# Raw rows through TensorE with centred weights, the reciprocal root applied later, and a new order

## What was changed

For A1, A3 and F3 (LATE) the transpose takes x itself as soon as the residual has been added, and no longer waits for the normalised rows. The means are taken off on the weights' side, once: a matrix `centre` (identity minus 1/128) is multiplied with the context (A1) and with w3 (F3), and the query weights of A3 get their row mean subtracted. The reciprocal root multiplies later: in the scale of the exponentials and on the negated maxima (A1, A3); in F3 on the logits, which go to SBUF, on the gate and on the final scale. The bias matmul of F3 moves into the setup. Waits that an engine has already made for the same or a higher count are left out on all engines, small carrier instructions (`sem_inc`) on VectorE go, some waits swap places, and ORDER is new throughout.

```diff
+LATE = ("A1", "A3", "F3")
...
+            def new(semaphore, count):
+                if seen.get(semaphore.name, 0) >= count:
+                    return False
+                seen[semaphore.name] = count
+                return True
             def full(stage, t=None):
                 bank = banks[FILLS[stage]]
-                eng.wait_ge(bank.full, bank.order[stage, t])
+                if new(bank.full, bank.order[stage, t]):
+                    eng.wait_ge(bank.full, bank.order[stage, t])
...
             def turn_x(k, t):
-                wait("xh_ready", NTH[k + ".norm", t])
+                if k in LATE:
+                    drained(BLOCKS[BLOCKS.index(k) - 1] + ".out", t)
+                else:
+                    wait("xh_ready", NTH[k + ".norm", t])
...
-                    last = pe.transpose(bank.tile[:, 0:P], xh[:, t, :], ident)
+                    last = pe.transpose(bank.tile[:, 0:P], x[:, t, :] if k in LATE else xh[:, t, :], ident)
...
+            def context_mid():
...
+                filled(mm(bank.tile[:, 0:CTX], centre[:, :], ctxT[:, :]), bank)
+            def w3_mid_():
...
+                mm(bank.tile[:, 0:F3_COLS], centre[:, :], W["w3"])
+                filled(mm(bank.tile[:, 2 * P:2 * P + PROJ + NL3], ones[:, :], w3_bias[:, :]), bank)
...
             def f3_all(t):
                 drained("F3.xT", t)
-                drained("w3sim")
                 bank = free("F3.all", t)
-                mm(bank.tile[:, 0:F3_COLS], xT[:, t, :], W["w3"], stop=False)
-                filled(mm(bank.tile[:, 0:PROJ + NL3], ones[:, :], w3_bias[:, :], start=False), bank)
+                drained("w3mid")
+                filled(mm(bank.tile[:, 0:F3_COLS], xT[:, t, :], w3_mid[:, :]), bank)
...
             def maxima(k, q, t):
...
                 if q not in SUBTRACTED[k]:
+                    if k in LATE:
+                        n = link(last)
+                        yield
+                        wait("rstd_ready", NTH[k + ".rstd", t])
+                        after(n)
+                        last = dve.tensor_scalar(mx[:, t, heads], mx[:, t, heads], rstd[:, t:t + 1], None, ALU.mult)
                     inc(last, "max_" + k)
...
                     last = act.activation(p[:, h, :], bank.tile[:, h * CTX:(h + 1) * CTX], Exp, bias=mx[:, t, head],
-                                          accum_out=rs[:, t, head])
+                                          scale=scale, accum_out=rs[:, t, head])
...
+            def f3_logits(t):
+                bank = full("F3.all", t)
+                wait("rstd_ready", NTH["F3.rstd", t])
+                drained("w3mid")
+                inc(dve.scalar_tensor_tensor(out=lg[:, t, :], in0=bank.tile[:, 0:PROJ + NL3], scalar=rstd[:, t:t + 1],
+                                             in1=w3_rows[:, :], op0=ALU.mult, op1=ALU.add), "logits_ready")
...
             def f3_scale(t):
                 wait("expsum_F3", t)
-                scale_done["F3", t] = link(dve.reciprocal(sc[:, t, 3:4], sc[:, t, 1:2]))
+                n = link(dve.reciprocal(sc[:, t, 7:8], sc[:, t, 1:2]))
+                yield
+                after(n)
+                scale_done["F3", t] = link(dve.tensor_scalar(sc[:, t, 3:4], sc[:, t, 7:8], rstd[:, t:t + 1], None, ALU.mult))
```

More of the change, by code:

```diff
@@ L95 @@
[L95 to L104, removed]
@@ L135 @@
[L135 to L139, removed]
+cT g.picks d.cstats d.cstats d.cstats g.ctx d.ctx d.centre A0.stats:0 v0 A0.stats:0 A0.stats:1 c.cT A0.stats:0
@@ new lines @@
+F0.h3:0 A0.res:1 c.ctc d.t0 k2 F0.h2:0 d.t2 F0.logits:0 F0.h1:0 F0.pick:0 F0.pick:0 F0.h3:0 F0.pick:0 F0.exp:0 d.sim2
+F0.h2:0 F0.pick:0 F0.stats:1 F0.pickT:0 F0.stats:1 F0.h0:0 F0.stats:1 F0.cpick:0 F0.rstd:1 v2 F0.h0:0 c.v2 F0.norm:1
+F0.k0:0 F0.k2:0 g.v2q0 F0.r0:0 F0.xT:1 F0.h1:0 g.v2q1 F0.r0:0 F0.k1:0 F0.k3:0 c.k2 F0.r1:0 F0.out:0 F0.cxT:1 F0.o0:0
+g.k2q0 F0.r2:0 F0.r1:0 F0.logits:1 c.temp d.t0 F0.r2:0 F0.o0:0 g.k2q1 F0.scale:0 F0.r3:0 F0.o1:0 g.units F0.o1:0
+F0.scale:0 F0.pick:1 F0.r3:0 F0.o2:0 F0.pick:1 g.k2q2 F0.o2:0 d.t2 F0.exp:1 F0.o3:0 g.v2q2 F0.pick:1 F0.o3:0 F0.h1:1
@@ new lines @@
+F0.res:0 F0.h2:1 d.t0 d.wq3 F0.h1:1 F0.pick:1 A1.stats:0 F0.h3:1 F0.scale:1 A1.stats:0 simnorm F0.h2:1 d.simd F0.h0:1
+g.simn F0.pickT:1 F0.h0:1 F0.cpick:1 F0.h3:1 g.v2q3 d.simn F0.k2:1 F0.k1:1 d.t1 g.k2q3 F0.r2:1 F0.k3:1 F0.k0:1 F0.r3:1
+A1.xT:0 w2a F0.r0:1 F0.r3:1 F0.r0:1 w2a A1.stats:0 F0.r1:1 A1.rstd:0 F0.out:1 c.w2a F0.o0:1 F0.r1:1 F0.o0:1 F0.r2:1
+d.biases F0.o1:1 A1.cxT:0 F0.o1:1 A1.s:0 F0.o2:1 A1.max:0 F0.scale:1 F0.o2:1 A1.max:0 d.simn d.simn A1.exp:0 F0.o3:1
+d.simn F0.o3:1 A1.pT:0 F0.res:1 A1.cpT:0 A1.scale:0 A1.stats:1 A1.xT:1 A1.out:0 d.simn A1.cxT:1 w2c A1.stats:1
@@ L140 @@
+A3.cb:1 F3.rstd:0 F3.all:0 F3.late:0 A3.ob:1 F3.q:0 A3.ob:1 F3.square:0 A3.cc:1 F3.downT:0 F3.floor:0 F3.pick:0
+F3.rn:0 F3.pick:0 F3.pick:0 F3.pick:0 F3.base:0 F3.exp:0 A3.oc:1 F3.cdownT:0 A3.res:1 F3.stats:1 F3.xT:1 F3.scale:0
+F3.stats:1 F3.cxT:1 F3.stats:1 F3.all:1 F3.rstd:1 F3.out:0 F3.late:1 F3.q:1 F3.pick:1 F3.square:1 F3.pick:1 F3.pick:1
+F3.scale:0 F3.pick:1 F3.base:1 F3.downT:1 F3.floor:1 F3.res:0 F3.cdownT:1 F3.rn:1 F3.out:1 F3.exp:1 F3.scale:1
+F3.scale:1 F3.res:1
 """.split()
@@ L173 @@
     NORMED_VECTOR |= counted(*(f"{k}.n{q}" for q in NORMED_BY_VECTOR))
+VECTOR_LAST = {(k, t): max(ORDER.index((f"{k}.n{q}", t)) for q in NORMED_BY_VECTOR)
+               > max(ORDER.index((f"{k}.n{q}", t)) for q in NORMED_BY_POOL) for k in SUBTRACTED for t in range(TILES)}
 TANH_F2 = counted("F2.t0", "F2.t1", "F2.t2")
@@ L344, in free @@
                 bank = banks[FILLS[stage]]
-                if bank.order[stage, t] > 1:
+                if new(bank.drained, bank.order[stage, t] - 1):
                     eng.wait_ge(bank.drained, bank.order[stage, t] - 1)
@@ L350, in drained @@
                 bank = banks[FILLS[stage]]
-                eng.wait_ge(bank.drained, bank.order[stage, t])
+                if new(bank.drained, bank.order[stage, t]):
+                    eng.wait_ge(bank.drained, bank.order[stage, t])
             def wait(name, n=0):
-                eng.wait_ge(events[name], n + 1)
-            return full, free, drained, wait
+                if new(events[name], n + 1):
+                    eng.wait_ge(events[name], n + 1)
+            return full, free, drained, wait, new
         def inc(ins, name):
@@ L381, in _ @@
         def _(sp):
-            full, free, drained, wait = helpers(sp)
+            full, free, drained, wait, new = helpers(sp)
             sp.dma_start(ctx[:, :], ctx_in).then_inc(s_c_loaded, 16)
@@ L396, in _ @@
         def _(pe):
-            full, free, drained, wait = helpers(pe)
+            full, free, drained, wait, new = helpers(pe)
             def filled(ins, bank):
@@ L416, in warm @@
             def warm(stage, t):
-                pe.wait_ge(s_ones, 1)
+                if new(s_ones, 1):
+                    pe.wait_ge(s_ones, 1)
                 adds = stage not in FILLS
@@ L428, in cT @@
             def cT():
-                pe.wait_ge(loaded["base"], 16)
+                if new(loaded["base"], 16):
+                    pe.wait_ge(loaded["base"], 16)
                 wait("ctx_norm")
@@ L449, in fold @@
                 drained("k0" if what == "a" else "v0")
-                pe.wait_ge(loaded[w], 16)
+                if new(loaded[w], 16):
+                    pe.wait_ge(loaded[w], 16)
                 bank = free(f"{what}{q}")
@@ L463, in context @@
             def context(k, w):
-                pe.wait_ge(loaded["att23"], 16)
-                pe.wait_ge(s_ct_loaded, 16)
+                if new(loaded["att23"], 16):
+                    pe.wait_ge(loaded["att23"], 16)
+                if new(s_ct_loaded, 16):
+                    pe.wait_ge(s_ct_loaded, 16)
                 bank = free(k)
@@ L472, in fold_keys @@
                 wait("spread_k3", SPREAD[f"g.k3q{q}", None])
+                wait("wq3_centred")
                 bank = free(f"f3q{q}")
-                filled(mm(bank.tile[:, 0:SB], W["wq3T"],
+                filled(mm(bank.tile[:, 0:SB], wq3_mid[:, :],
                           spread["k3"][:, q * HB:(q + 1) * HB, :].rearrange("p h c -> p (h c)")), bank)
@@ L535, in scores @@
                 if k == "A0":
+                    drained("A0.xT", t)
                     drained(f"a{q}")
-                    drained("A0.xT", t)
+                    free(stage, t)
                     wait("mask_ready")
-                    pe.wait_ge(s_ones, 2)
-                    free(stage, t)
+                    if new(s_ones, 2):
+                        pe.wait_ge(s_ones, 2)
                     mm(bank.tile[:, 0:SB], xT[:, t, :], A0[:, q * SB:(q + 1) * SB], stop=False)
@@ L559, in turn_probs @@
                 hi = CUTS[GROUPS[group][1] - 1][1]
-                for q in range((hi - 1) // SB + 1):
-                    if q in NORMED_BY_POOL:
-                        wait(f"normed_{k}_pool", NORMED_POOL[f"{k}.n{q}", t])
-                    else:
```

(125 more changed lines are left out.)

188 lines of the change are left out of this document (113 added, 75 removed), and 2 rows, old and new, of the table BANK_FILLS.

## What the kernel has to compute

```python
# x (4, 512, 128), ctx (4, 77, 128), mask (4, 77); layer i = 0..3; LN without gain, eps 1e-5
x = x + tanh(g_xattn[i]) * attention_i(LN(x), ctx)
x = x + tanh(g_ffn[i])   * feedforward_i(LN(x))
# A0: 16 heads of 64, masked, plus a silu feed-forward beside it
# F0: top-1 of 8 experts, relu          # A1: softmax(LN(x) @ ctx.T) @ ctx
# F1: ternary weights, rows quantised   # A2: 16 heads of 8 with biases
# F2: 16 experts, top 2 groups, top 4   # A3: 16 heads of 8
# F3: h @ W.T + softmax weight of the best of 4 low-rank experts * up(down(h)),
#     the expert picked by cosine similarity of a 32-wide projection
```

## Where the time went without the edit

| | |
|---|---|
| median of 3 runs | 132.09 us (131.95 to 133.04) |
| the profiled execution's own time | 132.24 us |
| its span, slowest core (3) | 130.5 us |
| spans of the other cores | 127.6 to 130.3 us |
| mean granted TensorE clock | core 6: 1.000 (127.6 us); core 3: 0.974 |
| busy: PE, DVE, ACT, POOL | 113.2, 88.1, 61.9, 36.9 us |
| chain that ended last | PE 55%, DVE 21%, ACT 8%, DMA 5%, issue 5%, POOL 3% |

### Its profile

The page is one execution under the profiler, slowest core; times in us unless marked ns, Lnnn a source line. Parts: engine busy times, 40 slices in busy tenths (PEclk is TensorE's granted clock), DMA queues, the critical chain, the costliest instruction groups (busy, mean ns, idle before and its releaser), DMA issues.

```text
span 130.5 us, 2667 instructions; the slowest of 8 cores (127.6 to 130.5 us)
## 1 busy us (share of the span) xinstructions
PE 113.2 (87%) x839; PEld 96.1 (74%) x839; DVE 88.1 (68%) x347; ACT 61.9 (47%) x238; POOL 36.9 (28%) x66
## 2 busy tenths in 40 slices
PE   6769999999999999767987789889989897879771
PEld 4448688999999999645755456869989684569650
DVE  1441875894655457589859589945999969982641
ACT  4117797924154154342371649952522009884131
POOL 4130047041104134519800216250100013542310
PEclk9999999999999999995599999999999999999999
DMA  3899999960000000000000000000000000000001
GB/s 105 149 325 319 311 330 332 320 225 0 5 0 0 5 0 0 0 0 8 3 0 0 0 0 0 8 0 0 0 0 8 0 0 0 0 0 5 0 0 40
DMA packets 2389, 8.14 MB, mean 62 GB/s; under 512 B 507, under 2 KB 1224, under 8 KB 1992
## 3 DMA queue, kind: packets, MB, share of 16 engines
q1 hardware_dynamic: 2232, 7.77, 19.3%
q10 hardware_dynamic: 144, 0.20, 0.5%
HBM read 7.84 MB, written 0.13 MB: 61 GB/s over the span
## 4 chain that ended last, share of the span: by engine, by line
PE 55%; DVE 21%; ACT 8%; DMA 5%; issue 5%; POOL 3%; SPq 1%; DVEq 0%; ACTq 0%
PE psum_S L405 21%; PE psum_O L405 19%; PE psum_T L405 6%; DMA pack_wq<-in_w_wq 5%; PE psum_T L413 5%; DVE mx L1356 4%; DVE pr L1363 2%; ACT pr L941 2%; PE psum_X L405 2%; DVE rs L1371 1%; DVE x L1331 1%; PE psum_X L528 1%; DVE pr L1383 1%; ACT B L900 1%; POOL pr L1105 1%
## 5 line engine op out<-in xcount | busy, mean ns | idle before, releaser
L1087 POOL TENSOR_TENSOR rstd<-ve,half 128x1 f32<-128x1 f32 x16 | 9.2, 573 | 48.0 <-DVE ve L1297 48.0
L1105 POOL TENSOR_TENSOR pr<-pr,ri 128x308 f32<-128x308 f32 x18 | 12.9, 721 | 25.1 <-DVE ri L1376 25.1
L405 PE MATMUL psum_O<-B,pT 128*128 128x128 f32 (+1 forms) x120 | 15.9, 277 | 0.8 <-ACT pT L949 0.8
L941 ACT ACTIVATE pr<-psum_S,mx 128x77 f32<-128x77 f32 x48 | 15.1, 339 | 2.4 <-DVE mx L1356 2.4
L405 PE MATMUL psum_S<-xT,pack_top 128*128 128x128 f32 x120 | 15.6, 278 | 0.0
L405 PEld LDWEIGHTS psum_O<-B,pT 128*128 128x128 f32 (+1 forms) x120 | 14.6, 192 | 1.0 <-issue 1.0
L1356 DVE TENSOR_REDUCE mx<-psum_S 128x4 f32<-128x308 f32 x24 | 10.7, 469 | 5.7 <-PE psum_S L405 5.6
L405 PEld LDWEIGHTS psum_S<-xT,pack_top 128*128 128x128 f32 x120 | 14.3, 192 | 0.2 <-issue 0.2
L949 ACT ACTIVATE pT<-psum_T 128x512 f32<-128x512 f32 (+1 forms) x18 | 9.3, 528 | 5.4 <-PE psum_T L413 5.4
L405 PE MATMUL psum_S<-A,xT 128*128 128x308 f32 x32 | 10.3, 432 | 0.6 <-ACT xT L925 0.6
L413 PE MATMUL psum_T<-pack_base,pr 128*128 128x128 f32 (+1 forms) x60 | 9.2, 276 | 1.6 <-POOL pr L1105 1.0
(11 more groups left out here) (250 smaller groups left out, 259.2 us busy)
## 6 DMA issues: line engine op xcount, KB each, us to landing
pack_top<-in_w_top SPq DMA_DIRECT2D x1, 1736.0 KB, 21.2
pack_top<-in_w_top SPq DMA_DIRECT2D x1, 1116.0 KB, 12.7
pack_top1b<-in_w_top1b SPq DMA_DIRECT2D x1, 1024.0 KB, 15.7
pack_ff<-in_w_ff SPq DMA_DIRECT2D x1, 768.0 KB, 8.8
pack_tern<-in_w_tern SPq DMA_DIRECT2D x1, 768.0 KB, 16.6
pack_att<-in_w_att SPq DMA_DIRECT2D x1, 521.5 KB, 17.3
pack_wq<-in_w_wq SPq DMA_DIRECT2D x1, 512.0 KB, 6.8
pack_wo<-in_w_wo SPq DMA_DIRECT2D x1, 512.0 KB, 9.6
```

The lines of the kernel that those rows point to most:

```text
L405: return pe.matmul(out, stationary, moving, start=start, stop=stop, skip_group_check=True)
L941: last = act.activation(p[:, h, :], bank.tile[:, h * CTX:(h + 1) * CTX], Exp, bias=mx[:, t, head], accum_out=rs[:, t, head])
L1087: inc(pool.tensor_tensor(rstd[:, t:t + 1], ve[:, t:t + 1], half[:, :], ALU.pow), "rstd_ready")
L1105: inc(pool.tensor_tensor(p, p, inv, ALU.mult), f"normed_{k}_pool")
```

## A guess before measuring

TensorE was taken to bound the kernel to about 50 us, then hand-overs between engines, and VectorE in the fourth attention. 132.1 - 1.6 - 1.2 - 0.7 - 0.4 - 0.3 + 0.4 = 128.3 us, range 126.4 to 130.6.

## Measured

The edit saved 3.3% of the run time.

The changed kernel took 127.83 us (median of 4 runs, 127.24 to 128.28) beside 132.56 us for the kernel before: ratio 0.9665, interval 0.9624 to 0.9706. Its profiled execution has spans of 123.3 to 125.2 us over the cores. Some executions of any kernel take over 1.5% longer than its fastest; the ratios leave these out and compare with the kernel before on the same chip, which took 133.2 us (median) beside the first four experiments and 132.4 us beside the last four.

A forecast was written before the change was run, and what follows sets the result against it.

The forecast's parts named there:

- The end: Last block, second row tile: transpose right after the residual, picking 2.0 us earlier, about 0.4 given back; net minus 1.6 us.
- The fourth attention: At its entry, scores of tile 0 come during VectorE's 0.96 us wait and two normalisations go; net minus 1.2 us.
- The second attention: At its entry, where TensorE works 7.31 of 10 us, a shorter entry saves perhaps 0.7 us.
- the clock: Behind the second attention's entry, a denser TensorE stretch may keep the granted clock up in part: another 0.4 us saved.
- Fewer waits: Spread over all engines, fewer waits save 0.3 us.
- New setup work: Context matmul, centred weight matmul of 194 columns and copies, partly where TensorE is full: plus 0.4 us.
- The risk: Before 50 us an early stage lands behind a late wait, or the clock falls longer; two 3 us losses: about 133.8 us.

The follow-up runs named there:

- first four experiments: Old order with fewer waits alone; new order without raw rows; raw rows in old order; kernel before with 17 more small matmuls: 131.93, 130.91, 135.36 and 135.89, 132.19 us.
- last four: The changed kernel with all waits back, or with normalised rows in F3, A3 or A1 alone: 129.11, 130.93, 127.56 and 131.46 us.

## Review

### Why the prediction was right in its sum and wrong in several of its terms

The forecast was 128.3 us from 132.1; the kernel took 127.83 us beside 132.56 for the one before (ratio 0.9665). The main cause of the gain is that raw rows shorten the entries of the second attention and of the last block, in an order laid out for them; fewer waits are the second. With normalised rows put back in the second attention alone the kernel took 131.46 us (ratio 0.9899), in the last block alone 130.93 us (0.9875), which includes 1.2 us that this kernel lost in the fourth attention by its order. Raw rows with the old order took 135.4 to 135.9 us (1.0154), the new order without raw rows 130.91 us (0.9807), fewer waits without either 131.93 us (0.9835): neither raw rows nor the order makes the gain alone.

On a core at full clock the stretch from the first attention's last residual to the last output fell by 4.72 us, from 93.06 to 88.34. Compared block by block between the kernels, 1.77 of it are fewer waits. Up to the end of the third attention the new order with a normalised second attention gives 0.73 more (54.44 to 53.71 us), and raw rows there another 1.38 (to 52.33). The last block gives 1.27 (6.25 to 4.98). The third feed-forward and the fourth attention lose 0.43 (30.60 to 31.03). The clock comes on top, on the cores where it had fallen.

- **The end, forecast 1.6 us: right in mechanism and size.** The residual that ends the fourth attention is followed by the last block's transpose after 0.41 us instead of 2.26, and by the last output after 4.98 us instead of 6.57. Picking was forecast 2.15 us behind the residual; it came after 2.17. With fewer waits alone this stretch took 6.25 us, so 0.3 of the 1.6 is theirs. And it holds only where the order lets it: in the old order the raw transpose stood behind another one in TensorE's queue and the stretch took 6.59 us.
- **The fourth attention, forecast 1.2 us: the step that failed.** The gap on VectorE closed as forecast and the first maxima came ahead of the residual, but the block took 15.01 instead of 15.23 us and the one before it 0.1 more; fewer waits alone had already made it 15.07 and the one before it 0.4 shorter. With normalised rows there alone the whole took 127.56 us, no slower; on cores at full clock the two blocks took 31.70 instead of 31.03 us, so the raw rows, with their order there, are worth 0.67. Two things were missed. The work moves to ScalarE: the exponentials with a column of roots as scale follow each other every 0.39 us instead of 0.30. For 16 of them that is 1.4 us, and ScalarE was then busy all 6.00 us from 102 to 108. The Trainium skill, "ScalarE: Activation LUTs", section "What ACT_TABLE_LOAD costs", states about 93 ns for each per-partition pointer operand; the trace's 0.09 us agrees. And the new order puts 12 small extra matmuls for the last block (1.31 us in the chain that ends the attention) ahead of its last four matmuls: the last exponential came 8.11 us behind the residual of the block before instead of 9.54, but the attention's own residual followed it after 6.90 us instead of 5.53. With normalised rows in the attention and the same matmuls ahead it was 6.62. What each of the two costs by itself was not tested.
- **The second attention, forecast 0.7 us plus 0.4 for the clock: mis-sized.** The attention went from 5.58 to 4.22 us, while the block before it grew by 0.9. The seven cores whose clock fell before spent 14.55 to 15.77 us in the second feed-forward where the eighth spent 14.27: 0.3 to 1.5 us of low clock. After, all eight keep 2.4 GHz and take 13.0. With normalised rows back in the second attention, one core kept the clock and lost 1.35 us; on seven the clock fell to a mean of 0.50 to 0.75 from 58 to 62 us and the second feed-forward took up to 2.6 us longer. How busy TensorE was ahead of it does not explain which core falls: 8.02 and 8.03 us of ten on a core that lost the clock and on the one that kept it, and with fewer waits alone seven cores kept it at 7.34. That a denser stretch would keep the clock up, as was forecast, is thus not shown. Filling the old kernel's gaps with small matmuls held the clock up too but delayed the attention by 0.45 us; it took 132.19 us (0.9943).
- **Fewer waits, forecast 0.3 us: too small.** Alone they gave 0.9835 (0.9738 to 0.9932), 1.8 us by the residuals; put back into the changed kernel they cost 1.15 us by the residuals (129.11 us).
- **New setup work, forecast plus 0.4 us: near in the old order, not seen in the new one.** With raw rows in the old order the first feed-forward, where much of it lies, takes 19.84 us instead of 19.32. In the new order it takes 20.21 us with that work and 20.25 without it: there the 0.9 us more are the order's.
- **The order was named only as a risk.** It gains 0.96 us in the third attention, whose form doesn't change (15.85 against 14.89 us with the same waits), and in the second feed-forward 13.95 falls to 13.01 us where the clock stays up. It loses 0.9 us in the first feed-forward and 1.1 in the fourth attention (15.07 to 16.17 us, both with normalised rows there, the second beside the last block's raw rows). What in the order makes the gains wasn't taken apart. The risk's own sum is off: two losses of 3 us on top of 128.3 are 134.3 us and not 133.8.

So the sum came out near by luck: a term that mostly wasn't there (1.2 us in the fourth attention) made up for what was forecast too small in the waits and the second attention.

### What to carry to other kernels

A shorter chain into a block pays only if the queue of the next engine reaches that instruction when it becomes ready: change the form and the order together, and look at what stands ahead of it in the queue. When work is moved from one engine's column operation into another engine's scale operand, price that operand by the number of instructions that carry it, on the engine that may become the next limit. A longer entry can be followed by a second loss: here 1.35 us more in the second attention came, on seven of eight cores, with a low clock and up to 2.6 us more in the block behind it, so read both stretches. And look at what a new order puts ahead of a block's last matmuls: 12 small ones took 1.31 us in the chain here.

### What was not expected of the hardware

- An exponential of 128x77 with a per-partition column as scale beside the bias took 0.41 us and followed its neighbour after 0.39; with the bias column alone 0.32 and 0.30.
- Waits repeated for a count already reached, and the carrier instructions, cost time: with both left out and a few waits swapped in place (2,471 instructions instead of 2,667), the path from the first attention's last residual to the output fell from 93.06 to 91.29 us; with only these two put back into the changed kernel it rose from 88.34 to 89.49. How much is the waits' and how much the carriers' was not separated.
- With normalised rows in the second attention of the changed kernel and the same instructions on all cores, one core of eight kept a granted clock of 1.00 through 50 to 72 us while the others fell; TensorE was busy 8.03 us of the first ten on it and 8.02 on one that fell. With fewer waits alone seven cores kept 1.00 there at 7.34 us of ten.
